# Mixing 96 chunks of filtered spectra: three half-precision products with scales found on the chip, in place of float32 matmuls

## The chip, the cores and the metric

The kernel runs on one core of a Trainium2 chip. The metric is the device time of one execution in microseconds (us), the median of several runs. TensorE is called PE in the profile, VectorE DVE, ScalarE ACT, GpSimd POOL (Pool in the text) and SyncE SP; PEld are TensorE's weight loads, and SPq and POOLq are the queues through which SP and Pool request DMA transfers.

## What is computed

Two layers work on an image of 4 x 128 x 64 x 64: a group norm with an involution convolution, and then, on 4096 tokens of 128 channels, window attention and a spectral filter bank. The part that matters here is the last one, cut from the reference:

```python
def _compute_spectral(u, sigma, phi, Mpp, Mpm):
    U_plus, U_minus = _stu_conv(phi, u, PADDED_SL)     # causal FFT filtering, 16 filters
    s = sigma ** SIGMA_POW
    out = jnp.einsum('btkd,k,kde->bte', U_plus, s, Mpp)
    out = out + jnp.einsum('btkd,k,kde->bte', U_minus, s, Mpm)
    return out
...
for i, frac in enumerate((1, 2, 4, 8)):
    xi = x[:, :T // frac]
    si = _stu(xi, sigma, phi, M_u[i], M_phi_plus[i], M_phi_minus[i])
    si = jnp.pad(si, ((0, 0), (0, T - si.shape[1]), (0, 0)))
    outs.append(si)
```

Every token prefix (whole, half, quarter, eighth) is filtered by 16 filters, and the 2 x 16 results of a token, 128 channels each, are mixed by 32 matrices of 128 x 128 into one row of 128. The autoregressive part (AR) adds three more products.

## The kernel before

The work is done in stages, with a barrier between them. Stage 1 (from about 125 us) is the involution, stage 2 the two layer norms and the attention (from about 557 us). Stage 3 (from about 937 us) adds the AR products and brings the tokens, cut into pieces, into the frequency domain. Stage 4 (from about 1154 us to the end) filters, mixes and transforms back.

**Stage 1** has 16 units. Pool normalizes a strip of the image for each unit (`strip`, L518) and then, as work on the side, builds one of the 16 pairs of mixing matrices: sum and difference of the two raw matrices (L525), a factor for each of four sets (L529), running sums over the sets (L532). The result `mt` has one buffer; SP stores it to the table `mats` in DRAM. PE starts a unit with the reduction of the strip (`reduce`, L564), then transposes windows of it (L587) and multiplies; VectorE copies kernels (L758) and adds results to X (`add`, L768) in eight steps of a unit, r = 0 to 7. Pool's next strip waits for the window transposes of the unit before.

**Stage 3.** PE multiplies the AR parts (L1278) into one of two PSUM buffers, VectorE adds them to X (L1345), 32 times in four batches; then PE transforms pieces (L1299), ScalarE writes the half-precision high halves (L1328), VectorE the low halves (L1348), and SP stores them to `ufreq`. Pool has no work in this stage.

**Stage 4** has 96 chunks of frequencies in four groups (48, 24, 12 and 12 chunks; a group is a set of token segments). A chunk is eight filtering units and eight mixing parts:

- `conv` (L1523) multiplies half-precision spectra (`area`) and filters (`F`) for one unit into the PSUM buffer `psC[par]`, par = unit mod 2.
- The result is copied to the float32 buffer `Y[s]`, s = chunk mod 2: ScalarE copies the even units (L1612), VectorE the odd ones (L1656). The first copy of a chunk waits until the mixing of the chunk two before is through with this `Y[s]` (semaphore `m_used`).
- `mixdown` (L1543) is a part of four float32 matmuls of 256 columns with matrices `M`, added up in `psZ`. ScalarE writes a mixed chunk out (`mixed_out`, L1621).

PE executes in the order in which the program is written. Filtering units and mixing parts alternate, and mixing lags behind: unit 0 of a chunk, part 7 of the chunk two before, unit 1, part 0 of the chunk before, unit 2, part 1, and so on. The first two chunks of a group have units alone; the last two are mixed after the units have ended. Then come transposes (L1556), inverse transforms (L1565) and the addition of the rest (`xo`, L1673), eight to 32 items a group. SP asks for the data of a chunk in 18 requests (L1439, L1442), in a slot that gets free when the units of the chunk two before are done. Pool loads the matrices of the next group (L1476).

## Time and profile before

| what | value |
|---|---|
| time, median of 3 runs | 3086.41 us (3085.33 to 3087.16) |
| the profiled execution, and its span | 3090.75 us, 3089.0 us |
| PE busy | 2751.8 us (89%) |
| PEld busy | 2199.6 us (71%) |
| DVE busy | 1186.3 us (38%) |
| ACT busy | 948.8 us (31%) |
| POOL busy | 344.3 us (11%) |
| L1543, mixing matmuls | 1496.6 us, 6144 passes, 387 ns each |
| L1656 and L1612, copies of `psC` to `Y` | 470.0 us and 392.9 us, 384 each |

The profile shows one execution. Busy times of engines overlap, so they don't add up to the span. A float32 matmul stands as two passes in it. The mean of a line is a mean over all its records; the records overlap a little, so that the distance of two starts tells better what a piece of work takes. A bracket behind a timeline row gives the idle time of that engine before it and whose work ended the wait.

### The profile page before, as it was taken

What the parts mean: (1) busy time and instruction counts of PE and PEld (TensorE: products, weight loads), DVE (VectorE), ACT (ScalarE), POOL (GpSimd) and SP (SyncE); (2) the same over time, 40 slices, a digit from 0 to 9 for tenths busy, and PEclk for the clock granted to TensorE, in tenths of its full rate; (3) what the DMA queues carried; (4) which work ended last, traced back from release to release, by engine and by line L of the source; (5) the groups of instructions that cost most, each with busy time, mean ns of one, the idle gap of its engine ahead of it and who ended that gap; (6) DMA issues with size and microseconds to landing.
All of it is one profiled execution on the core that took longest, in us unless ns stands there. A gap on an engine that the chain in (4) does not pass through costs nothing.

```text
span 3089.0 us, 74414 instructions
## 1 busy us (share of the span) xinstructions
PE 2751.8 (89%) x30969; PEld 2199.6 (71%) x30969; DVE 1186.3 (38%) x1908; ACT 948.8 (31%) x1354; POOL 344.3 (11%) x346
## 2 busy tenths in 40 slices
PE   2398899689958977999999999989999987999998
PEld 1277777556644436888888888878888875777887
DVE  4655455867883342222222222222222212222221
ACT  1033333667761342222222222222222211222221
POOL 1543344023300001000000000020000000000000
PEclk9599999999999998999999999999999998999999
DMA  5111111000001453222222222353333332222111
GB/s 186 34 40 40 45 44 38 2 3 3 3 1 67 170 222 92 65 61 63 63 61 65 60 63 61 64 140 55 52 52 53 52 90 47 41 38 72 24 22 33
DMA packets 139942, 184.43 MB, mean 60 GB/s; under 512 B 37813, under 2 KB 83223, under 8 KB 138519
## 3 DMA queue, kind: packets, MB, share of 16 engines
q1 hardware_dynamic: 134871, 164.53, 20.7%
q0 software_dynamic: 4864, 16.78, 1.7%
q8 instruction: 173, 2.83, 0.4%
q14 instruction: 34, 0.28, 0.0%
HBM read 125.60 MB, written 55.64 MB: 59 GB/s over the span
## 4 chain that ended last, share of the span: by engine, by line
PE 53%; SPq 5%; DMA 3%; issue 1%; DVE 0%; ACT 0%; POOL 0%; DVEq 0%; POOLq 0%
PE psZ L1543 40%; PE psC L1523 10%; SPq L1442 4%; PE psZ L1565 3%; DMA F<-filt 2%; SPq L1439 1%; DMA xo<-spill 1%; PE psT L1556 1%; DVE Y L1656 0%; DMA inv<-dft 0%; ACT Y L1612 0%; POOL area L1498 0%; DVE xo L1673 0%; POOL out_x L1494 0%; ACT zT L1629 0%
## 5 line engine op out<-in xcount | busy, mean ns | idle before, releaser
L1543 PE MATMUL psZ<-Y,M 128*128 128x256 f32 x6144 | 1496.6, 387 | 0.0
L1543 PEld LDWEIGHTS psZ<-Y,M 128*128 128x128 f32 x6144 | 1113.0, 191 | 143.5
L1656 DVE COPY Y<-psC 128x1024 f32<-128x1024 f32 x384 | 470.0, 1224 | 1265.7 <-PE psC L1523 1265.7
L1612 ACT ACTIVATE Y<-psC 128x1024 f32<-128x1024 f32 x384 | 392.9, 1023 | 1311.5 <-PE psC L1523 827.4
L1523 PE MATMUL psC<-F,area 128*128 128x64 f16 (+2 forms) x6144 | 476.3, 221 | 70.1 <-DMA F<-filt 58.5
L1523 PEld LDWEIGHTS psC<-F,area 128*128 128x128 f16 (+1 forms) x6144 | 368.1, 99 | 200.9 <-issue 51.0
L1476 POOL DMA_DIRECT2D M<-mats x16 | 8.7, 547 | 1837.9 <-PE psZ L1543 1537.7
L647 ACT ACTIVATE win<-psX 100x1024 f32<-100x1024 f32 x128 | 131.0, 1023 | 219.8 <-PE psX L587 219.8
L758 DVE COPY wide<-psW 100x1024 f32<-100x1024 f32 x128 | 152.4, 1220 | 57.4 <-PE psW L575 57.1
L587 PE MATMUL psX<-weights,strip 128*100 128x128 f32 x1024 | 144.2, 286 | 24.4 <-issue 13.7
L587 PEld LDWEIGHTS psX<-weights,strip 128*100 128x100 f32 x1024 | 115.8, 135 | 38.1 <-issue 23.9
L575 PE MATMUL psW<-red,taps 98*100 98x64 f16 x2048 | 114.3, 215 | 1.8 <-DVE red L750 1.0
L600 PEld LDWEIGHTS psM<-wide,win 100*32 100x32 f32 x8192 | 85.9, 111 | 35.6 <-issue 31.9
L1565 PE MATMUL psZ<-inv,zT 128*128 128x256 f32 x384 | 96.5, 390 | 15.4 <-DVE xo L1673 14.4
L600 PE MATMUL psM<-wide,win 100*32 100x32 f32 x8192 | 101.4, 200 | 9.5 <-DVE wide L758 5.3
L575 PEld LDWEIGHTS psW<-red,taps 98*100 98x100 f16 x2048 | 105.4, 130 | 5.9 <-DVE red L750 1.3
L1299 PE MATMUL psF<-shared 128*128 128x512 f32 x192 | 89.3, 602 | 11.4 <-DVE shared L1348 11.4
L1010 POOL TENSOR_SCALAR_AFFINE_SELECT shared<-shared 64x1024 f32<-64x1024 f32 x64 | 73.1, 1142 | 224.0 <-ACT shared L1124 221.9
L1278 PE MATMUL psA<-XN,mu 128*128 128x512 f32 (+1 forms) x240 | 89.0, 533 | 8.1 <-DVE mu L1337 8.1
L839 PE MATMUL ln_psB<-weights,shared 128*128 128x128 f32 x256 | 43.9, 298 | 54.6 <-DVE shared L910 43.5
L1673 DVE TENSOR_TENSOR xo<-psZ,xo 128x256 f32<-128x256 f32 x64 | 27.0, 425 | 168.4 <-PE psZ L1565 91.5
L1565 PEld LDWEIGHTS psZ<-inv,zT 128*128 128x128 f32 x384 | 70.3, 196 | 24.2 <-issue 14.8
(197 smaller groups left out, 2107.3 us busy)
## 6 DMA issues: line engine op xcount, KB each, us to landing
area<-ufreq SPq DMA_DIRECT2D x504, 128.0 KB
ufreq<-shared SPq DMA_DIRECT2D x48, 512.0 KB, 3.0
F<-filt SPq DMA_DIRECT2D x576, 24.0 KB
X<-in_x SPq DMA_DIRECT2D x4, 2048.0 KB, 15.3
mats<-mt SPq DMA_DIRECT2D x16, 512.0 KB, 3.3
spill<-X SPq DMA_DIRECT2D x4, 2048.0 KB, 6.3
M<-mats POOLq DMA_DIRECT2D x16, 512.0 KB, 9.1
xo<-spill SPq DMA_DIRECT2D x32, 256.0 KB, 6.0
```

The lines of the kernel that those rows point to most:

```text
L575: last = nc.tensor.matmul(psW[0:WINP, (cl + 1 + g) % 2, at * BLKS:(at + 1) * BLKS], taps[:, g, at], red[:, cl % 2, at * BLKS:(at + 1) * BL ...
L587: last = nc.tensor.transpose(psX[0:WINP, nb * P:(nb + 1) * P], flat[:, nb, 40 * r:40 * r + WINP], ident[:])
L600: last = nc.tensor.matmul(bank[32 * ct:32 * ct + 32, :, r % 2 * 4:r % 2 * 4 + 4, nb * 4:nb * 4 + 4], win[:, r % 2, nb, 32 * ct:32 * ct + 3 ...
L647: nc.scalar.activation(win[:, r % 2].rearrange("p n c -> p (n c)"), psX[0:WINP], ACT.Copy).then_inc(t_out, 1)
L758: nc.vector.tensor_copy(band[:, cl % 2, :, g], src).then_inc(w_out, 1)
L1299: last = nc.tensor.matmul(psF[:, f % 2, half], fwd[:, d * P:(d + 1) * P], uT[:, p % 2, half * CH:(half + 1) * CH], start=True, stop=True)
L1442: sp.dma_start(Fs[row + par:row + g.pieces:2], bass.AP(filt.tensor, at, [[VK * 2, half], [F_BIN, g.bins], [1, run]])).then_inc(u_in[s], 16)
L1523: last = nc.tensor.matmul(psC[:, par, at:at + n], U[:, w, par, b], Fs[:, w, 1 - par:3 - par], start=True, stop=True, skip_group_check=True)
L1543: last = nc.tensor.matmul(psZ[:, s, 0:COLS], M[:, kq], bass.AP(Y, first, [[4 * YH, P], [across, 2], [2 * G2, B * g.bins], [1, G2]]), start ...
L1565: last = nc.tensor.matmul(psZ[:, y % 2, 0:SEG], zT[:, y % 2, d * P:(d + 1) * P], inv[:, d], start=(d == 0), stop=(d == DB - 1), skip_group ...
L1612: nc.scalar.activation(dst, src, ACT.Copy).then_inc(y_out[0], 1)
L1656: nc.vector.tensor_copy(dst, src).then_inc(y_out[1], 1)
```

## The change

The mixing is done with three half-precision products for each float32 product: high half of the matrix by high half of Y, high by low, and low by high. So that the halves lie in the range of half precision, both factors are scaled, with scales that the kernel finds from the largest filter value and the largest matrix value. Five places change.

- Stage 1: after step r = 5 of a unit, VectorE takes the largest element of `mt` (`largest`), and Pool waits for it (`mt_max`) before it writes the next `mt`.
- Stage 3: SP loads the high filter table (96 x 6144, half precision), VectorE reduces it after the first batch of AR adds; two small transposes, some operations on single numbers and a matmul give the three scales on all partitions after the third batch (`scaled`). PE's first piece waits for them.
- Stage 3: Pool scales and splits the matrices in 16 pieces (load from `mats`, three operations on 128 x 1024, store to `mats16`).
- Stage 4: `Y` and `M` are half precision with a high and a low half. ScalarE writes the high half of all eight units of a chunk (L1717 of the new kernel), VectorE the low half of all eight (L1761), and a unit's `psC` buffer is free when the low half is written (`y_lo`). In `Y` the 2 x 64 columns of a filter now lie in rows of 128, so that a copy writes single elements in steps of 256 bytes.
- Stage 4: a mixing part is twelve half-precision matmuls of 256 columns (L1647), read at a step of two elements. The order of columns in `psC` changes with it, and `mixed_out` scales back.

```diff
@@ stage 1, Pool and VectorE
                         if u:
                             pool.wait_ge(mats_out, 16 * u)
+                            pool.wait_ge(mt_max, u)
...
+                    def largest(b, cl):
+                        u = 4 * b + cl
+                        dve.wait_ge(mt_step, (u + 1) * (2 * NE - 1))
+                        nc.vector.tensor_reduce(mmax[:, bass.ds(u, 1)], mt[:].rearrange("p i q c -> p (i q c)"), AX.X, ALU.max,
+                                                apply_absolute_value=True).then_inc(mt_max, 1)
...
+                            if r == 5:
+                                largest(b, cl)
@@ stage 3, SP
+                    sp.dma_start(largest, bass.AP(filt.tensor, 0, [[F_BIN, BINS // 2], [BINS // 2 * F_BIN, 2], [1, F_RI]])).then_inc(range_in, 16)
...
+                    sp.wait_ge(range_in, 16)
@@ stage 3, Pool (new)
+                    load(0)
+                    load(1)
+                    pool.wait_ge(scaled, 1)
+                    for j in range(4 * NE):
+                        s = j % 2
+                        pool.wait_ge(raw_ld[s], 16 * (j // 2 + 1))
+                        if j >= 2:
+                            pool.wait_ge(split_out[s], 16 * (j // 2))
+                        nc.gpsimd.tensor_scalar(m32[:, s], m32[:, s], scales[:, 1:2], None, ALU.mult).then_inc(split_step, 1)
...
+                        nc.gpsimd.tensor_copy(m16[:, s, 0], m32[:, s]).then_inc(split_step, 1)
...
+                        nc.gpsimd.tensor_tensor(m16[:, s, 1], m32[:, s], m16[:, s, 0], ALU.subtract).then_inc(split_step, 1)
...
+                        pool.dma_start(mats16[j // 4, :, :, j % 4 * CUT:(j % 4 + 1) * CUT], m16[:, s]).then_inc(split_out[s], 16)
+                        if j + 2 < 4 * NE:
+                            load(j + 2)
@@ stage 3, TensorE and VectorE
+                        if b == 1:
+                            pe.wait_ge(range_rows, 2)
...
+                        if b == 2:
+                            pe.wait_ge(range_done, 1)
+                            nc.tensor.matmul(psU[:, 2, 0:3], one_row[:], rng[0:1, 5:8], start=True, stop=True).then_inc(scales_mm, 1)
...
+                        else:
+                            pe.wait_ge(scaled, 1)
...
+                        if b == 0:
+                            dve.wait_ge(range_in, 16)
+                            nc.vector.tensor_reduce(rng[0:BINS // 2, 0:1], largest, AX.XY, ALU.max,
+                                                    apply_absolute_value=True).then_inc(range_rows, 1)
@@ stage 4
-                        pe.wait_ge(y_out[par], 1 + 4 * c + wg)
+                        pe.wait_ge(y_lo, 8 * c + u + 1)
...
-                            at = s * 2 * YH + k * COLS
-
-                            first, across = (at, YH + G2) if q == 0 else (at + YH, G2 - YH)
-                            last = nc.tensor.matmul(psZ[:, s, 0:COLS], M[:, kq],
-                                                    bass.AP(Y, first, [[4 * YH, P], [across, 2], [2 * G2, B * g.bins], [1, G2]]),
-                                                    start=(kq == 0), stop=(kq == 2 * NK - 1), skip_group_check=True)
+                            for mh, yh in ((0, 0), (0, 1), (1, 0)):
+                                at = (s * 2 + yh) * 2 * YP + 2 * k * XS
+                                first, across = (at, YP + 1) if q == 0 else (at + YP, 1 - YP)
+                                last = nc.tensor.matmul(psZ[:, s, 0:COLS], M[:, mh, kq],
+                                                        bass.AP(Y, first, [[8 * YP, P], [across, 2], [XS, 2], [2, XS // 2]]),
...
+                        if u == 0:
                             act.wait_ge(m_used, 4 * c + 4)
-                        dst, src = filtered(s, 0, wg)
-                        nc.scalar.activation(dst, src, ACT.Copy).then_inc(y_out[0], 1)
+                        dst, src = filtered(s, 0, u)
+                        nc.scalar.activation(dst, src, ACT.Copy, scale=scales[:, 0:1]).then_inc(y_hi, 1)
...
-                        nc.vector.tensor_copy(dst, src).then_inc(y_out[1], 1)
+                        low, src = filtered(s, 1, u)
+                        high, _ = filtered(s, 0, u)
+                        nc.vector.scalar_tensor_tensor(out=low, in0=src, scalar=scales[:, 0:1], in1=high, op0=ALU.mult,
+                                                       op1=ALU.subtract).then_inc(y_lo, 1)
```

Where the instructions stand, at three places. A row is the program line, the operation, output and inputs, the output's size, and in brackets the semaphores that it waits for. **Pool in stage 1**, one unit: before,

```order
L518 TENSOR_SCALAR strip<-X,dstat 128x32x7 [waits t_mm1]
L518 TENSOR_SCALAR strip<-X,dstat 128x6x320
L518 TENSOR_SCALAR strip<-X,dstat 128x32x7
L525 TENSOR_TENSOR mt<-m_raw 128x4x128 [waits mats_out,raw_in]
L525 TENSOR_TENSOR mt<-m_raw 128x4x128
L529 TENSOR_SCALAR mt<-mt,mix 128x256 [waits raw_used]
L529 TENSOR_SCALAR mt<-mt,mix 128x256 x3
L532 TENSOR_TENSOR mt<-mt 128x256 [waits mt_step] x3
```

and after:

```order
L529 TENSOR_SCALAR strip<-X,dstat 128x32x7 [waits t_mm1]
L529 TENSOR_SCALAR strip<-X,dstat 128x6x320
L529 TENSOR_SCALAR strip<-X,dstat 128x32x7
L537 TENSOR_TENSOR mt<-m_raw 128x4x128 [waits mt_max,mats_out,raw_in]
L537 TENSOR_TENSOR mt<-m_raw 128x4x128
L541 TENSOR_SCALAR mt<-mt,mix 128x256 [waits raw_used]
L541 TENSOR_SCALAR mt<-mt,mix 128x256 x3
L544 TENSOR_TENSOR mt<-mt 128x256 [waits mt_step] x3
```

The order is the same; the first write of `mt` has a wait more, `mt_max`. It is given by **VectorE in stage 1**, here from the last kernel copy of step 4 to step 6 (L780 is the add, L787 the reduction):

```order
L770 COPY wide<-psW 100x64x16 [waits w_mm]
L774 REGISTER_ALU
L780 ISA [waits o_mm1]
L780 SCALAR_TENSOR_TENSOR X<-psM,span_m,X 128x8x32
L780 SCALAR_TENSOR_TENSOR X<-psM,span_m,X 128x8x32 [waits o_half]
L786 REGISTER_ALU
L787 REGISTER_ALU [waits mt_step]
L787 TENSOR_REDUCE mmax<-mt 128x1
L768 REGISTER_ALU
L770 COPY wide<-psW 100x64x16 [waits w_mm]
```

The reduction stands behind the add of step 5 and ahead of the copies of step 6. **PE in stage 4**, around the change of a chunk (unit 0, part 7, unit 1, part 0, unit 2): before,

```order
L1515 ISA [waits u_in1]
L1523 MATMUL psC<-F,area 128x256 [waits y_act]
L1523 MATMUL psC<-F,area 128x256 x3
L1543 MATMUL psZ<-Y,M 128x256 x4
L1523 MATMUL psC<-F,area 128x256 [waits y_dve]
L1523 MATMUL psC<-F,area 128x256 x3
L1531 REGISTER_ALU
L1543 MATMUL psZ<-Y,M 128x256 [waits z_out,m_in0,y_dve,y_act]
L1543 MATMUL psZ<-Y,M 128x256 x3
L1515 REGISTER_ALU
L1523 MATMUL psC<-F,area 128x256 [waits y_act]
L1523 MATMUL psC<-F,area 128x256 x3
```

and after:

```order
L1619 ISA [waits u_in1]
L1627 MATMUL psC<-F,area 128x256 [waits y_lo]
L1627 MATMUL psC<-F,area 128x256 x3
L1647 MATMUL psZ<-Y,M 128x256 x12
L1619 REGISTER_ALU
L1627 MATMUL psC<-F,area 128x256 [waits y_lo]
L1627 MATMUL psC<-F,area 128x256 x3
L1634 REGISTER_ALU
L1647 MATMUL psZ<-Y,M 128x256 [waits m_in0,z_out,y_lo]
L1647 MATMUL psZ<-Y,M 128x256 x11
L1619 REGISTER_ALU
L1627 MATMUL psC<-F,area 128x256 [waits y_lo]
```

The alternation is kept; a part has twelve matmuls, and every unit waits for VectorE's `y_lo`. **ScalarE in stage 4** at the same place: before,

```order
L1610 ISA [waits c_mm]
L1612 ACTIVATE Y<-psC 128x16x64 [waits m_used]
L1616 ISA
L1621 ISA [waits m_used]
L1621 ACTIVATE area<-psZ 128x4x16x2
L1621 ISA
L1621 ACTIVATE area<-psZ 128x4x16x2
L1608 REGISTER_ALU
L1612 ACTIVATE Y<-psC 128x16x64 [waits c_mm]
```

and after:

```order
L1715 ISA [waits c_mm]
L1717 ACTIVATE Y<-psC,scales 128x32x32 [waits m_used]
L1713 REGISTER_ALU
L1717 ACTIVATE Y<-psC,scales 128x32x32 [waits c_mm]
L1721 ISA
L1726 ISA [waits m_used]
L1726 ACTIVATE area<-psZ,scales 128x4x16x2
L1726 ISA
L1726 ACTIVATE area<-psZ,scales 128x4x16x2
L1713 REGISTER_ALU
L1717 ACTIVATE Y<-psC,scales 128x32x32 [waits c_mm]
```

There is a second write of `Y` ahead of `mixed_out`, since ScalarE serves both `psC` buffers; the first still waits for `m_used`.

## Rows read from the trace of the kernel before

**Rows 1.** The line of the page that gives the chain's shares by line
```profile
PE psZ L1543 40%; PE psC L1523 10%; SPq L1442 4%; PE psZ L1565 3%; DMA F<-filt 2%; SPq L1439 1%; DMA xo<-spill 1%; PE psT L1556 1%; DVE Y L1656 0%; DMA inv<-dft 0%; ACT Y L1612 0%; POOL area L1498 0%; DVE xo L1673 0%; POOL out_x L1494 0%; ACT zT L1629 0%
```

**Rows 2.** Windows; stretch, us, busy of each engine (instructions), PEclk, DMA, GB/s
```profile
1183.00:2015.00 832.00, 831.39 (x4576) 700.82 (x4576) 231.00 (x189) 208.86 (x284) 1.59 (x3) 1.00 0.24 63
```

**Rows 3.** Timeline, last stage; start, us, instruction, [idle before <-its releaser]
```profile
1513.44 0.60 PE L1523 MATMUL psC<-F,area 96*128 96x256 f16 x4
1513.88 1.89 PE L1543 MATMUL psZ<-Y,M 128*128 128x256 f32 x8
1515.61 0.60 PE L1523 MATMUL psC<-F,area 96*128 96x256 f16 x4
1515.81 1.02 ACT L1612 ACTIVATE Y<-psC 128x1024 f32<-128x1024 f32 x1 [5.04 <-PE psZ L1543]
```

**Rows 4.** Instructions of line 1543; ns min/median/max, first group and last group
```profile
L1543 PE MATMUL psZ<-Y,M x78: 377/379/382, 1997.3 to 2013.9; 128*128 128x256 f32 x78
L1543 PE MATMUL psZ<-Y,M x76: 387/387/472, 3048.9 to 3066.0; 128*128 128x256 f32 x76
```

**Rows 5.** Timelines, last stage: SP's requests, the second group's end, the third's loads
```profile
1494.71 0.32 SPq L1439 DMA_DIRECT2D area<-ufreq  x1
1497.05 0.33 SPq L1439 DMA_DIRECT2D area<-ufreq  x1
...
2522.15 2.90 PE L1565 MATMUL psZ<-inv,zT 128*128 128x256 f32 x6 [9.99 <-DVE xo L1673]
...
2633.38 0.26 SPq L1439 DMA_DIRECT2D area<-ufreq  x1
...
2656.53 0.64 PE L1523 MATMUL psC<-F,area 128*128 128x64 f16 x16 [2.59 <-DMA F<-filt]
```

**Rows 6.** Groups by line and form; count, busy us, mean ns, idle
```profile
L287 ACT ACTIVATE filt_sb<-psF 96x384 f16<-96x384 f32 x8 | 4.8, 597 | 8.1 <-PE psF L271 8.1
```

**Rows 7.** Timeline of the frequency transform in stage 3
```profile
1096.50 1.22 DVE L1348 TENSOR_TENSOR shared<-psF,shared 128x1024 f16<-128x1024 f32 x1 [1.44 <-ACT shared L1328]
1097.20 1.02 ACT L1328 ACTIVATE shared<-psF 128x1024 f16<-128x1024 f32 x1 [0.73 <-PE psF L1299]
1097.87 1.95 PE L1299 MATMUL psF<-shared 128*128 128x512 f32 x4 [0.71 <-DVE shared L1348]
1098.26 1.22 DVE L1348 TENSOR_TENSOR shared<-psF,shared 128x1024 f16<-128x1024 f32 x1 [0.53 <-ACT shared L1328]
```

**Rows 8.** Timelines of stage 1, all engines
```profile
128.19 3.90 PE L564 MATMUL psW<-strip,wrT 128*96 128x256 f32 x8 [4.88 <-POOL strip L518]
131.91 1.75 PE L587 MATMUL psX<-weights,strip 128*100 128x128 f32 x8
...
151.22 3.86 PE L564 MATMUL psW<-strip,wrT 128*96 128x256 f32 x8
...
285.52 3.85 PE L564 MATMUL psW<-strip,wrT 128*96 128x256 f32 x8
...
302.27 3.60 POOL L518 TENSOR_SCALAR strip<-X,dstat 128x224 f32<-128x224 f32 x3 [12.22 <-PE psX L587]
302.82 0.99 DVE L768 SCALAR_TENSOR_TENSOR X<-psM,span_m,X 128x256 f32 x2
...
312.15 2.34 POOL L532 TENSOR_TENSOR mt<-mt 128x256 f32<-128x256 f32 x3
313.65 1.06 PE L587 MATMUL psX<-weights,strip 128*100 128x128 f32 x8
...
519.64 3.86 PE L564 MATMUL psW<-strip,wrT 128*96 128x256 f32 x8
```

**Rows 9.** Groups by line, then timelines: adds in stage 3, Pool's first step after
```profile
L1184 DVE TENSOR_REDUCE red<-shared 128x16 f32<-128x1024 f32 x32 | 38.8, 1212 | 14.0 <-POOL shared L1010 14.0
...
1012.15 0.69 DVE L1345 TENSOR_TENSOR X<-psA,X 128x512 f32<-128x512 f32 x1 [2.02 <-PE psA L1278]
...
1154.97 2.32 POOL L1476 DMA_DIRECT2D M<-mats  x4 [300.22 <-POOLq L1246]
```

More of the change, by code:

```diff
@@ L1 @@
+import math
 from contextlib import ExitStack
@@ L68 @@
 U_SCALE = 32.0
+Y_SCALE = 65000.0 / (PIECES * P * math.sqrt(P) * U_SCALE * math.sqrt(2.0))
+M_SCALE = 32000.0
 MAGIC = 1.5 * 2.0 ** 23
@@ L122, in program @@
         gate = sb("gate", [P, NE])
+        mmax = sb("mmax", [P, NK])
+        scales = sb("scales", [P, 3])
         stX = ExitStack()
@@ L427, in program @@
             mats_out = sem("mats_out")
+            mt_max = sem("mt_max")
             wr_scaled = sem("wr_scaled")
@@ L1227, in program @@
             ut = shared[:, 2 * PIECE:(2 + RING) * PIECE].bitcast(F16).rearrange("p (s h z) -> p s h z", s=RING, h=2)
+            free = 8 * PIECE + DFT_N
+            largest = shared[0:BINS // 2, free:free + 3072].bitcast(F16).rearrange("p (w z) -> p w z", w=2)
+            m32 = shared[:, free + 3072:free + 5120].rearrange("p (s z) -> p s z", s=2)
+            m16 = shared[:, free + 5120:free + 7168].bitcast(F16).rearrange("p (s h z) -> p s h z", s=2, h=2)
+            rng = sb("rng", [P, 8], on=st3)
             psA = ps("psA3", [P, 2, CH], st3)
@@ L1242, in program @@
             f_stored = [sem(f"f_stored{n}") for n in range(RING)]
+            range_in = sem("range_in")
+            range_rows = sem("range_rows")
+            range_mm = sem("range_mm")
+            range_done = sem("range_done")
+            range_step = sem("range_step")
+            scales_mm = sem("scales_mm")
+            scaled = sem("scaled")
+            raw_ld = [sem("raw_ld0"), sem("raw_ld1")]
+            split_step = sem("split_step")
+            split_out = [sem("split_out0"), sem("split_out1")]
             AG = 2 * NGRP
@@ L1522, in conv @@
                                 at = (wl * B + b) * n
-                                last = nc.tensor.matmul(psC[:, par, at:at + n], U[:, w, par, b], Fs[:, w, 1 - par:3 - par],
+                                last = nc.tensor.matmul(psC[:, par, at:at + n], U[:, w, par, b], Fs[:, w, :, 1 - par:3 - par],
                                                         start=True, stop=True, skip_group_check=True)
@@ L1529, in mixdown @@
                         if part == 0:
-                            for par in range(2):
-                                pe.wait_ge(y_out[par], 1 + 4 * c + 4)
+                            pe.wait_ge(y_lo, 8 * c + 10)
                             pe.wait_ge(z_out, c + 1)
@@ L1617, in mixed_out @@
                         n = B * g.segs
-                        src = psZ[:, s, 0:COLS].rearrange("p (o w x r) -> p o w x r", o=2, w=g.bins, r=2)
+                        src = psZ[:, s, 0:COLS].rearrange("p (o r w x) -> p o w x r", o=2, w=g.bins, r=2)
                         for po in range(2):
@@ L1621, in mixed_out @@
                             last = nc.scalar.activation(bass.AP(area, at, [[20480, P], [2, g.bins], [DFT_N, n], [1, 2]]),
-                                                        src[:, po], ACT.Copy)
+                                                        src[:, po], ACT.Copy, scale=scales[:, 2:3])
                         last.then_inc(z_out, 1)
@@ L1632, in _ @@
                         for s in range(2):
-                            for wg in range(4):
-                                filtered_out(g, 0, s, wg)
+                            for u in range(UNITS):
+                                filtered_out(g, 0, s, u)
                         with act.Fori(1, g.chunks // 2, 1) as j:
@@ L1637, in _ @@
                                 filtered_out(g, j, s, 0)
+                                filtered_out(g, j, s, 1)
                                 mixed_out(g, j - 1, s)
-                                for wg in range(1, 4):
-                                    filtered_out(g, j, s, wg)
+                                for u in range(2, UNITS):
+                                    filtered_out(g, j, s, u)
                         for s in range(2):
```

83 lines of the change are left out of this document (58 added, 25 removed).

## The prediction

> **What bounds the kernel now.** I read the chain that ended last first, then the windows of each stage, then timelines inside them. In the chain the mixing (psZ L1543) holds 40% of the span and the filtering (psC L1523) 10% [rows 1]: both are TensorE, in the last stage. In the stretch of its first and longest group, 48 chunks, TensorE is busy 831.39 of 832 us at a granted clock of 1.00, the upper of its two levels (2.4 GHz), while VectorE has 231.00, ScalarE 208.86 and DMA a share of 0.24 [rows 2]. So there the time is TensorE's instruction list. One step of the list starts at 1513.44 (four half-precision filtering matmuls), goes on at 1513.88 (one mixing part: four float32 matmuls, which the trace shows as eight passes) and repeats at 1515.61 [rows 3]: a filtering unit costs 0.44 and a mixing part 1.73. A chunk is eight of each, 17.4.
>
> **The mixing matmuls.** Four filtering matmuls of 256 half-precision columns, each with weights of its own, take 0.44, 0.11 each; a part becomes twelve of that size, 1.32. They read at a step of four bytes, where the filtering reads runs. The nearest rows on runs are float32 passes: 379 ns in the first group, whose runs are 32 bytes, 387 in the last, whose runs are 8 [rows 4]. Eight more per matmul would be 118, or 1.42. I take 1.36, nearer to the adjacent reads: a part saves 0.37. First group, 48 x 8 parts: 142. Second, 24 chunks: 71. Fourth, 12: 35.5. The third does not wait for TensorE alone: the first request for a chunk went out at 2633.38 and its filtering began at 2656.53, 23 later, after a wait of 2.59 for DMA [rows 5]. A load is asked for only when its slot is free, so a shorter chunk shortens the pair of chunks only in part: of 35.5 I keep 13. While TensorE finishes the last two chunks of groups one and two it is followed by work that waits for output rows anyway (a stall of 9.99 for the adds, xo, at 2522.15 [rows 5]), so ten parts in each save nothing: -7.4. Together +254.
>
> **The evacuation.** Today ScalarE copies even units out of PSUM and VectorE odd ones; afterwards ScalarE writes the high half of every unit, then VectorE the low half, and the buffer is free after both. ScalarE's 128x1024 takes 1.02 [rows 3]. The new form has a scale pointer and writes two bytes at a time at steps of 256 bytes. Its nearest rows are 0.597 for 384 half-precision elements written at steps of four bytes [rows 6], which is 1.59 if all of it scales, and 1.02 for half-precision output in runs (1097.20 [rows 7]); I take 1.25, below the middle, since today's write, in scattered runs of eight bytes, is no slower than one in runs. VectorE's nearest row is 1.22, a subtraction of a half-precision operand with half-precision output [rows 7]; with a scale pointer and scattered operands I take 1.30. The hand-overs are 0.20 from TensorE to ScalarE (1515.61 to 1515.81 [rows 3]), 0.04 from ScalarE to VectorE (1097.20 + 1.02 to 1098.26) and 0.15 from VectorE back (1096.50 + 1.22 to 1097.87) [rows 7]. Chain: 0.20 + 1.25 + 0.04 + 1.30 + 0.15 = 2.94. Inside a chunk this is hidden: between the end of a unit and the start of the next one in its buffer lie two parts and a unit, 3.16, 0.22 more. ScalarE's mixed output (two pieces behind the second unit) fits before the third. SP's requests for a chunk stay hidden: six rounds of 1497.05 - 1494.71 = 2.34 [rows 5] are 14.0, a new chunk 8 x 1.80 + 1.14 = 15.5. The other order of psC's columns and the scale pointer of the mixed output move nothing that is waited for.
>
> At the change of chunk it isn't hidden. The high half of unit 0 must wait until the last part of the chunk two before has read this Y. That part stands right ahead of unit 1 in TensorE's list, and unit 2 needs the buffer of unit 0: between them lie only unit 1 and a part, 0.44 + 1.36 = 1.80. TensorE waits 2.94 - 1.80 = 1.14 at each change. Today the wait is there, too (ScalarE sat idle 5.04 for psZ [rows 3]), but 0.20 + 1.02 + 0.15 is shorter than 0.44 + 1.73. Cost: 46 changes in the first group, 52.4; 22 in the second, whose unit is 0.06 longer, 23.8; ten in the fourth, whose unit is 0.64 [rows 5], 9.5: -86. The first two chunks of a group have filtering units and no mixing yet, so they run at half the chain per unit: another -19 over three groups (the third's lie under its loads).
>
> **The wait in stage 1.** VectorE now takes the largest element of mt in step 5 of each unit, and Pool may not write the next mt before. In Pool's order mt stands between two strips, and TensorE's unit begins with the strip. What was parallel becomes a ring: unit start 285.52 to the end of step 5's add, 302.82 + 0.99 = 303.81, is 18.29 [rows 8]; the reduction 1.21 [rows 9]; mt from 305.87 (the strip's end, 302.27 + 3.60) to 312.15 + 2.34 = 314.49, 8.62 [rows 8]; the next strip 3.60; hand-overs 0.3. Sum 32.0. TensorE idles in each ring, and after such an idle (4.88 before 128.19) eight transposes took 1.75 where they take 1.06 at 313.65 [rows 8]: +0.7, 32.7. Today the fourteen intervals from the second unit's start at 151.22 to the last one's at 519.64 are 368.4, 26.3 each [rows 8]. 14 x 32.7 - 368.4 = 90; with the same wait behind the first unit I take **-92**. Bounds: 82 (no slow restart) and 115 (every instruction of the first 3.9 after an idle as much slower as those eight, and the first unit's wait in full). Nothing else hides it: PE, DVE and ACT all stand in the ring.
>
> **Stage 3.** VectorE's new reduction of the filter table, 96x6144, costs 6144 x 1.21/1024 = 7.3 [rows 9] in the middle of the AR adds. TensorE works on for two PSUM buffers, 2.71 each (an add of 0.69 after an idle of 2.02 [rows 9]): a stall of 2 to 7, I take 4. The small reductions, transposes and the table's 1.2 MB load beside the spill: 2 (0 to 5). Pool's new loop splits the matrices in 16 pieces of three operations on 1024 elements. Per operation its rows give 3.60 for the strip's 2368 elements, so 1.56, and 2.34 for three adds of 256, so 3.1 [rows 8]: 75 to 150 for the loop. It starts after the third of four rounds of adds (the 24th of 32 is at 1012.15) and those stalls, near 1018, and the last stage's first step on Pool, today at 1154.97 after 300.22 idle [rows 9], must wait for it: hidden, or over by up to 14. I take 2. Stage 3: **-8** (-2 to -26).
>
> **Sum.** 254 - 86 - 19 = +149 in the last stage; 149 - 92 - 8 = +49. The sum is made against the profiled execution, 3090.75, which is 4.3 above the median of the runs, 3086.41; against the median it gives 3037. Bounds by the uncertain terms: part 1.32 instead of 1.36 gives 23 more and 1.42 some 35 less; ScalarE 1.02 gives 18 more; stage 1 +10 to -23; stage 3 +6 to -18. As these don't fall together, the case reaches from 2990 to 3085.
>
> **Rival 1, slower: the evacuation becomes the bound.** If two-byte writes at wide steps are slow, every tenth of a microsecond on the chain costs 8 us (78 changes) until the 0.22 inside a chunk is gone; from there each of the four pairs of units pays, 38 us per tenth. The gain of 49 is gone at +0.30, so the point is high and low half together at 2.85 instead of 2.55. With ScalarE at 1.59 the time is 3037 + 18 + 46 = 3100; with both engines at 1.6, 3219. For it speaks the 0.597 [rows 6]. Against it: ScalarE's write to Y today, in pieces of eight bytes, takes 1.02 [rows 3], as its write in runs does [rows 7].
> The Trainium skill, "SBUF — State Buffer", section "Door 1: The DMA port swizzle", states 16-byte lines and a penalty for accesses that don't fall at least twice in a line; each write of the new evacuation would be alone in its line, so by it this rival would hold, and the page gives no price. One row agrees for TensorE's reads: L564, whose elements lie far apart, takes 3.85 for eight passes of 256, 0.48 each [rows 8], against 0.379. No row shows it for ScalarE's or VectorE's writes.
>
> **Rival 2, slower: the change doesn't do what it says.** Three half-precision products cost what one float32 product costs, since twelve weight loads per part are no longer hidden behind short matmuls. At 0.15 per matmul a part is 1.84; instead of 254 saved, some 75 are lost, and the changes and starts still cost about 75: near 3335. Against it stands that the filtering's four matmuls, with weights for each, need only 0.44 [rows 3].
> The Trainium skill, "TensorE: Matmul & The Clock Gate", section "The mechanism", says that weight loads overlap running matmuls only in other row groups. The mixing uses all rows, so by that rule this rival would hold; the 0.44 speaks against it.
>
> **Rival 3, faster: the ring in stage 1 closes early.** If mt's maximum is taken long before Pool needs it, only the last stage counts: 3037 - 92 = 2945. Against it stands the order: step 5 lies 18.29 behind the unit's start.
>
> **How the numbers follow.** Forecast 0.72, rival 1 0.12, rival 2 0.07, rival 3 0.09. The range reaches from rival 3 to just below rival 1's first price: 2940 to 3095, leaving out rival 2, most of rival 1 and the forecast's tails. A measurement of this kernel tells 0.2% (6 us) from no change. Faster: nine tenths of the forecast and rival 3, 0.74; within: 0.04; slower: rivals 1 and 2 and the forecast's end, 0.22.
>
> **What the profile afterwards would show.** Right: mixing parts of 1.32 to 1.42 between filtering units; one TensorE idle of about 1.1 per chunk, ended by VectorE's write of Y; ScalarE 1.1 to 1.4 and VectorE 1.2 to 1.4 per unit; unit starts of stage 1 about 32 apart, with Pool idle before mt until VectorE's reduction. Wrong: TensorE idle before most filtering units (rival 1), parts near 1.8 without idle (rival 2), stage 1 as long as today (rival 3), or a stage 4 that begins late because Pool still splits matrices.

## The result

The changed kernel takes 6104.78 us (median of 4 runs, 6102.75 to 6110.2), the kernel before 3085.87 beside it: a ratio of 1.978, 95% interval 1.975 to 1.981. It is about twice as long; 3037 was forecast, with a range from 2940 to 3095. The profiled execution of the changed kernel is 6104.09, its span 6102.3.

Where the time lies is read off two starts and the end. These are the AR matmuls and the matmuls of the filtering units, in the kernel before (lines 1278 and 1523) and in the changed one (1343 and 1627); the times behind the durations are the first and the last start of each.

```profile
L1278 PE MATMUL psA<-XN,mu x240: 385/610/796, 944.8 to 1033.2; 128*128 128x512 f32 x72, 128*128 128x256 f32 x48
L1523 PE MATMUL psC<-F,area x6144: 189/219/421, 1173.7 to 3048.8; 128*128 128x64 f16 x99, 96*128 96x256 f16 x50, 128*128 128x128 f16 x50
```

```profile
L1343 PE MATMUL psA<-XN,mu x240: 385/611/1055, 1027.5 to 1121.4; 128*128 128x512 f32 x72, 128*128 128x256 f32 x48
L1627 PE MATMUL psC<-F,area x6144: 192/242/421, 1264.4 to 6056.7; 128*128 128x64 f16 x99, 96*128 96x256 f16 x50, 128*128 128x128 f16 x50
```

| stretch | before | after | difference | forecast |
|---|---|---|---|---|
| to the first AR matmul (stages 1 and 2) | 944.8 | 1027.5 | +82.7 | +92 |
| from there to the first unit (stage 3) | 228.9 | 236.9 | +8.0 | +8 |
| from there to the end (stage 4) | 1915.3 | 4837.9 | +2922.6 | -149 |

Two of the three stretches came out about as worked out. All of the error is in the last stage. The chain that ended last (the page's line of shares, then two groups of the page: count | busy us, mean ns | idle time before) names the new bound:

```profile
DVE Y L1761 35%; ACT Y L1717 30%; PE psC L1627 6%; PE psZ L1647 4%; PE psZ L1670 1%; SPq L1546 0%; PE psT L1661 0%; DMA xo<-spill 0%; DMA F<-filt 0%; SPq L1543 0%; DMA inv<-dft 0%; POOL area L1602 0%; ACT zT L1734 0%; ACT area L1726 0%; DVE xo L1779 0%
...
L1761 DVE SCALAR_TENSOR_TENSOR Y<-psC,scales,Y 128x1024 f16<-128x1024 f32 x768 | 4071.6, 5320 | 620.4 <-ACT Y L1717 606.2
L1717 ACT ACTIVATE Y<-psC,scales 128x1024 f16<-128x1024 f32 x768 | 3993.9, 5279 | 655.5 <-PE psC L1627 359.1
```

Where the mixing stood in [rows 1], there stand the two evacuations, the writes of the high and the low half out of PSUM. ScalarE takes 5.279 us for a unit's high half and VectorE 5.320 for the low half; 1.25 and 1.30 had been taken. The window and the timeline of the first group show the same (columns as in [rows 2] and [rows 3]):

```profile
2000.00:3000.00 1000.00, 531.09 (x2638) 334.23 (x2636) 874.04 (x165) 864.79 (x205) 0.00 (x0) 0.66 0.08 22
```

```profile
2010.82 1.04 PE L1627 MATMUL psC<-F,area 96*128 96x256 f16 x4 [4.63 <-DVE Y L1761]
2011.64 2.77 PE L1647 MATMUL psZ<-Y,M 128*128 128x256 f16 x12
2011.89 10.68 ACT L1717 ACTIVATE Y<-psC,scales 128x1024 f16<-128x1024 f32 x2 [1.27 <-PE psC L1627]
2015.73 1.03 PE L1627 MATMUL psC<-F,area 96*128 96x256 f16 x4 [1.32 <-DVE Y L1761]
2016.56 2.77 PE L1647 MATMUL psZ<-Y,M 128*128 128x256 f16 x12
2016.73 10.88 DVE L1761 SCALAR_TENSOR_TENSOR Y<-psC,scales,Y 128x1024 f16<-128x1024 f32 x2 [1.06 <-ACT Y L1717]
...
2037.58 10.31 ACT L1717 ACTIVATE Y<-psC,scales 128x1024 f16<-128x1024 f32 x2 [3.54 <-PE psZ L1647]
```

TensorE waits before every unit for VectorE's write of Y, the sign that the prediction had named for rival 1. The two evacuating engines are busy 87 and 86% of the time. TensorE's granted clock is 0.66 in this stretch, against 1.00 in [rows 2]: between the waits some parts run at the upper level (2.4 GHz), where a part stands with 1.52, and many at the lower (1.2 GHz), where it stands with 2.77. The lower clock is a consequence of the waits: in runs_of_64 below, where most of them are gone, 700 us of the same group (1300 to 2000) have 1.00. It isn't quite free, since at a change of chunk ScalarE waits for the part that frees its Y (3.54 at 2037.58), and that part takes longer at the lower clock. What this adds to the time wasn't measured.

### The profile page after: what moved, and what is told of

Read it like the earlier page. It is cut to its first block, busy times and chain, and to the rows that moved or that the text cites. A ratio compares the mean times of both kernels' runs of the same rounds, so it can differ in the third digit from the quotient of the medians.

```text
span 6102.3 us, 82376 instructions
## 1 busy us (share of the span) xinstructions
PE 3445.2 (56%) x34045; PEld 2355.5 (39%) x34045; DVE 4813.1 (79%) x2320; ACT 4551.2 (75%) x1738; POOL 463.7 (8%) x426
## 4 chain that ended last, share of the span: by engine, by line
DVE 35%; ACT 31%; PE 12%; issue 1%; SPq 0%; DMA 0%; POOL 0%; ACTq 0%; DVEq 0%
DVE Y L1761 35%; ACT Y L1717 30%; PE psC L1627 6%; PE psZ L1647 4%; PE psZ L1670 1%; SPq L1546 0%; PE psT L1661 0%; DMA xo<-spill 0%; DMA F<-filt 0%; SPq L1543 0%; DMA inv<-dft 0%; POOL area L1602 0%; ACT zT L1734 0%; ACT area L1726 0%; DVE xo L1779 0%
## 5 line engine op out<-in xcount | busy, mean ns | idle before, releaser
L1761 DVE SCALAR_TENSOR_TENSOR Y<-psC,scales,Y 128x1024 f16<-128x1024 f32 x768 | 4071.6, 5320 | 620.4 <-ACT Y L1717 606.2
L1717 ACT ACTIVATE Y<-psC,scales 128x1024 f16<-128x1024 f32 x768 | 3993.9, 5279 | 655.5 <-PE psC L1627 359.1
L1627 PE MATMUL psC<-F,area 128*128 128x64 f16 (+2 forms) x6144 | 698.4, 277 | 2293.8 <-DVE Y L1761 2262.7
L1647 PE MATMUL psZ<-Y,M 128*128 128x256 f16 x9216 | 1867.9, 379 | 27.6 <-DVE Y L1761 27.6
L1627 PEld LDWEIGHTS psC<-F,area 128*128 128x128 f16 (+1 forms) x6144 | 427.2, 121 | 2646.2 <-DVE Y L1761 2555.6
L1647 PEld LDWEIGHTS psZ<-Y,M 128*128 128x128 f16 x9216 | 1204.0, 133 | 491.5 <-DVE Y L1761 28.9
L762 DVE SCALAR_TENSOR_TENSOR red<-psW,bred_n,red 32x1024 f16<-32x1024 f32 x16 | 20.5, 1282 | 218.1 <-ACT red L653 218.1
L1726 ACT ACTIVATE area<-psZ,scales 128x128 f32 (+1 forms) x192 | 93.2, 572 | 70.0 <-PE psZ L1647 70.0
L576 PE MATMUL psW<-strip,wrT 128*96 128x256 f32 x128 | 62.7, 646 | 87.7 <-POOL strip L529 87.7
L1449 DVE TENSOR_TENSOR shared<-psF,shared 128x1024 f16<-128x1024 f32 x48 | 58.8, 1225 | 57.5 <-ACT shared L1402 57.5
```

The lines of the kernel that those rows point to most:

```text
L576: last = nc.tensor.matmul(psW[0:3 * CR, cl % 2, m * 4 * BLKS:(m + 1) * 4 * BLKS], wrT[:], src, start=True, stop=True, skip_group_check=True)
L1627: last = nc.tensor.matmul(psC[:, par, at:at + n], U[:, w, par, b], Fs[:, w, :, 1 - par:3 - par], start=True, stop=True, skip_group_check=True)
L1647: last = nc.tensor.matmul(psZ[:, s, 0:COLS], M[:, mh, kq], bass.AP(Y, first, [[8 * YP, P], [across, 2], [XS, 2], [2, XS // 2]]), start=(kq ...
L1717: nc.scalar.activation(dst, src, ACT.Copy, scale=scales[:, 0:1]).then_inc(y_hi, 1)
L1726: last = nc.scalar.activation(bass.AP(area, at, [[20480, P], [2, g.bins], [DFT_N, n], [1, 2]]), src[:, po], ACT.Copy, scale=scales[:, 2:3])
L1761: nc.vector.scalar_tensor_tensor(out=low, in0=src, scalar=scales[:, 0:1], in1=high, op0=ALU.mult, op1=ALU.subtract).then_inc(y_lo, 1)
```

## The experiments

**What does a write cost?** The theory is rival 1's mechanism at another price: single half-precision elements at wide steps. The rivals were the step's being a power of two, the two engines blocking each other, and the scale pointer or half precision as such. The first run measures writes by themselves, appended to the kernel before. A form is a line such as these (1024 elements per partition; the lists hold step and count, in elements):

```diff
+    nc.scalar.activation(bass.AP(d16, 0, [[8192, P], [1, 32], [128, 32]]), bass.AP(psBench, 0, [[1024, P], [32, 32], [1, 32]]), ACT.Copy)   # single elements, 256 bytes
+    nc.scalar.activation(bass.AP(d16, 0, [[8192, P], [128, 32], [1, 32]]), bass.AP(psBench, 0, [[1024, P], [1, 32], [32, 32]]), ACT.Copy)   # runs of 64 bytes
```

> The kernel before, with a list of single writes appended after its last stage: ScalarE copies and VectorE copies of 1024 elements per partition out of PSUM, each form three times, alone on the chip: half precision and float32, in runs, and as single elements at steps of 4 to 264 bytes, pairs and fours of half-precision elements at 256 bytes, float32 at 16 and 256 bytes; then two forms on both engines at once. Theory A (a single element on its own at a wide step is what costs): the form of the changed kernel, half precision at 256 bytes, takes 5.2 to 5.3 us on ScalarE alone, runs of 64 bytes read from PSUM in another order take 1.0 to 1.3, and the cost appears at some step between 4 and 256 bytes; 264 bytes is as slow as 256. Theory B (a step that is a power of two hits one bank again and again): 264 bytes is fast, near 1.1. Theory C (the two engines block each other): alone the form takes 1.1 to 1.6, and 5 only where both write at once. Theory D (the pointer for the scale, or half precision as such): the form with pointer in runs is slow as well, or float32 at 256 bytes is fast while half precision in runs is slow.

This run, like pairs_on_scalar and runs_on_scalar_only below, is a single execution.

The timeline on ScalarE, each form three times; start, us for all three, line. In this order: half precision in one run (1704), single half-precision elements at 4, 8, 16, 64, 128, 256 and 264 bytes (1707 to 1725), single float32 elements at 16 and 256 bytes, pairs of half-precision elements (4 bytes) at 256 bytes (1734), runs of 64 bytes (1743), and with a scale pointer one run (1746) and single elements at 256 bytes (1749):

```profile
3099.66 3.13 ACT L1704 ACTIVATE d<-psBench 128x1024 f16<-128x1024 f32 x3
3102.82 3.97 ACT L1707 ACTIVATE d<-psBench 128x1024 f16<-128x1024 f32 x3
3106.82 7.36 ACT L1710 ACTIVATE d<-psBench 128x1024 f16<-128x1024 f32 x3
3114.22 14.14 ACT L1713 ACTIVATE d<-psBench 128x1024 f16<-128x1024 f32 x3
3128.39 13.88 ACT L1716 ACTIVATE d<-psBench 128x1024 f16<-128x1024 f32 x3
3142.30 14.22 ACT L1719 ACTIVATE d<-psBench 128x1024 f16<-128x1024 f32 x3
3156.56 14.23 ACT L1722 ACTIVATE d<-psBench 128x1024 f16<-128x1024 f32 x3
3170.82 14.03 ACT L1725 ACTIVATE d<-psBench 128x1024 f16<-128x1024 f32 x3
3184.88 5.95 ACT L1728 ACTIVATE d<-psBench 128x1024 f32<-128x1024 f32 x3
3190.86 5.70 ACT L1731 ACTIVATE d<-psBench 128x1024 f32<-128x1024 f32 x3
3196.60 3.14 ACT L1734 ACTIVATE d<-psBench 128x1024 f16<-128x1024 f32 x3
...
3206.10 3.13 ACT L1743 ACTIVATE d<-psBench 128x1024 f16<-128x1024 f32 x3
3209.26 3.40 ACT L1746 ACTIVATE d<-psBench,bench_one 128x1024 f16<-128x1024 f32 x3
3212.70 14.50 ACT L1749 ACTIVATE d<-psBench,bench_one 128x1024 f16<-128x1024 f32 x3
```

Per write: 1.04 in one run, 1.32 at a step of 4 bytes, 2.45 at 8 bytes, 4.71 at 16, and from there on flat, 4.74 at 256. The step's being a power of two does nothing (264 bytes: 4.68), and the pointer adds 0.09. A pair of elements at the same 256 bytes costs no more than in a run (1.05), float32 elements there 1.90. So it is neither half precision nor the wide step alone. Two things come together: an element is written without the neighbour in its four bytes, and few such elements lie in the same 16 bytes. At steps of 4, 8 and 16 bytes there are four, two and one of them, and the price nearly doubles each time; beyond 16 bytes it stays. VectorE's part of the same run: single elements at 256 bytes (1779), pairs (1791), then the subtraction with a second operand: all in runs (1803), that operand read at 256 bytes (1806), the output written at 256 bytes (1809), both (1812); last the two engines at once, four single-element writes each:

```profile
3292.27 14.20 DVE L1779 CAST d<-psBench 128x1024 f16<-128x1024 f32 x3
...
3332.20 3.75 DVE L1791 CAST d<-psBench 128x1024 f16<-128x1024 f32 x3
...
3347.30 3.92 DVE L1803 SCALAR_TENSOR_TENSOR d<-psBench,bench_one,e 128x1024 f16<-128x1024 f32 x3
3351.26 5.84 DVE L1806 SCALAR_TENSOR_TENSOR d<-psBench,bench_one,e 128x1024 f16<-128x1024 f32 x3
3357.14 14.38 DVE L1809 SCALAR_TENSOR_TENSOR d<-psBench,bench_one,e 128x1024 f16<-128x1024 f32 x3
3371.55 15.14 DVE L1812 SCALAR_TENSOR_TENSOR d<-psBench,bench_one,e 128x1024 f16<-128x1024 f32 x3
...
3395.31 21.19 ACT L1824 ACTIVATE e<-psBench,bench_one 128x1024 f16<-128x1024 f32 x4 [164.67 <-PEq L1754]
3395.33 20.77 DVE L1832 CAST d<-psOther 128x1024 f16<-128x1024 f32 x4 [0.52 <-PEq L1754]
```

VectorE pays the same: 4.73 for single elements, 1.25 for pairs. Reading single elements at 256 bytes is dearer as well, but far less (1.95 against 1.31). With both engines writing, each takes 5.2 to 5.3 in place of 4.7 to 4.8, close to the 5.279 and 5.320 of the changed kernel. What the engines cost each other is a tenth of the price.

**The same elements in another order.** The writes are turned into runs, in the changed kernel, by one edit in `filtered`, which both engines use:

```diff
-                    src = psC[:, par].rearrange("p (x z) -> p x z", z=2 * NK)
-                    return Y[:, s, half, par, :, wg * per:(wg + 1) * per].rearrange("p z x -> p x z"), src
+                    src = psC[:, par].rearrange("p (x z) -> p z x", z=2 * NK)
+                    return Y[:, s, half, par, :, wg * per:(wg + 1) * per], src
```

> The changed kernel with one edit: the two evacuations go through the same elements in another order, so that they write runs of 32 half-precision elements (64 bytes) and read PSUM at a step of 128 bytes. If wide single writes are what costs (theory A), ScalarE takes 1.05 to 1.4 and VectorE 1.2 to 1.4 per unit, the mixing part 1.32 to 1.42, one TensorE idle of about 1.1 per chunk remains, and the time is what the prediction's sum says without rival 1: 3037, from 2990 to 3085. If the engines were slow for another reason (theories C and D), or if reading PSUM at steps costs as much as writing at steps, the time stays above 5000.

Measured: 3007.31 (3000.25 to 3016.98), beside 3079.61 for the kernel before on that chip, ratio 0.976 (0.974 to 0.979). Undoing the wide writes alone takes away 3097 us. Reading PSUM at steps of 128 bytes costs nothing: in the table the runs of 64 bytes, which read so, take 1.04 as the one run does (lines 1743 and 1704). The timeline around a change of chunk shows the stage as it had been forecast:

```profile
1600.65 0.60 PE L1627 MATMUL psC<-F,area 96*128 96x256 f16 x4
1600.85 2.12 ACT L1717 ACTIVATE Y<-psC,scales 128x1024 f16<-128x1024 f32 x2 [2.05 <-PE psZ L1647]
1601.09 1.53 PE L1647 MATMUL psZ<-Y,M 128*128 128x256 f16 x12
1602.00 2.48 DVE L1761 SCALAR_TENSOR_TENSOR Y<-psC,scales,Y 128x1024 f16<-128x1024 f32 x2 [1.88 <-ACT Y L1717]
...
1603.34 0.61 PE L1627 MATMUL psC<-F,area 96*128 96x256 f16 x4 [0.72 <-DVE Y L1761]
...
1605.59 1.53 PE L1647 MATMUL psZ<-Y,M 128*128 128x256 f16 x12
...
1606.95 0.60 PE L1627 MATMUL psC<-F,area 96*128 96x256 f16 x4
```

A part is 1.36 (1605.59 to 1606.95), as taken. The chain from unit 1's start, when the last part has just ended, to unit 2 is 2.69 (1600.65 to 1603.34), where 2.94 had been taken; a unit and a part before it, 1.80, leave a wait of 0.89 for 1.14.

**Which engine, and which property of the write?** Two looks. In the first ScalarE writes pairs at steps of 256 bytes, VectorE runs; in the second ScalarE writes runs and VectorE keeps its single elements.

```diff
@@ pairs_on_scalar: ScalarE's view (VectorE's as in runs_of_64)
+                        return (dst.rearrange("p z (x r) -> p x z r", r=2),
+                                psC[:, par].rearrange("p (x r z) -> p x z r", r=2, z=2 * NK))
@@ runs_on_scalar_only: VectorE's view as in the changed kernel, ScalarE's
+                        return dst, src.rearrange("p x z -> p z x")
```

> As runs_of_64, but ScalarE writes pairs of neighbouring half-precision elements (4 bytes) at steps of 256 bytes, so that every pair lies in a line far from the last one, 512 such steps per unit. Theory A1 (what costs is a half-precision element written without its neighbour in the same four bytes): ScalarE stays at 1.05 to 1.15 and the time at that of runs_of_64, 3000 to 3017. Theory A2 (what costs is each step to a distant line, whatever lies there): ScalarE takes half of what 1024 such steps cost, about 2.5, the chain grows by 1.4, and by rival 1's own prices the time is 18 + 1.2 x 380 = 470 longer, near 3480.

> The changed kernel, but only ScalarE writes runs of 64 bytes; VectorE's low half keeps its single elements at steps of 256 bytes. If each engine's price is its own, VectorE (5.0 without ScalarE beside it) is alone the bound: 768 units of 5.1 are 3917, with the group ends near 4050 for the last stage, and the time is near 5310. If the two engines' writes mainly slowed each other, VectorE falls to 1.3 to 2.5 and the time below 4000.

Groups by line, ScalarE with the pairs, then VectorE with its single elements beside ScalarE's runs; last eight records of VectorE in the second run's timeline:

```profile
L1721 ACT ACTIVATE Y<-psC,scales 128x1024 f16<-128x1024 f32 x768 | 882.5, 1162 | 654.0 <-PE psC L1627 413.6 <-PE psZ L1647 239.2
```

```profile
L1764 DVE SCALAR_TENSOR_TENSOR Y<-psC,scales,Y 128x1024 f16<-128x1024 f32 x768 | 3659.6, 5162 | 34.0 <-ACT Y L1720 32.6
```

```profile
2002.84 38.44 DVE L1764 SCALAR_TENSOR_TENSOR Y<-psC,scales,Y 128x1024 f16<-128x1024 f32 x8
```

Pairs: 1.162 per unit and 3013.94 us, the time of the runs within what their executions differ by. So 512 steps of 256 bytes, with a pair at each, cost no more than runs, and theory A2's 2.5 is out. Distance has a smaller price of its own: a float32 element takes 1.86 ns at steps of 256 bytes (1.90 us for 1024) and 1.02 in a run (line 1701 of the table's run, 1.04 us). A pair doesn't show it, since two elements take about as long in a run, and a single half-precision element takes 4.6. Theory A1's wording is too wide as well, since the table's single elements at 4 bytes have no neighbour either and take 1.32. With VectorE alone at single elements the time is 5111.06, where 5310 was expected: eight records take 38.44, 4.8 each, a little less than the 5.05 of the table (1812), and they are the whole bound (VectorE sat idle 34.0 us in all before them). Without ScalarE's single elements beside it VectorE got faster by a tenth at most. So VectorE's half of the evacuation alone makes the kernel two thirds longer than before.

**The ring in stage 1.** The maximum of `mt` in step 0 or step 2 of a unit in place of step 5, on top of runs_of_64:

```diff
-                            if r == 5:
+                            if r == 0:      # runs_and_early_max; r == 2 in runs_and_max_in_step_2
                                 largest(b, cl)
```

> As runs_of_64, and the maximum of mt is taken in step 0 of a unit in place of step 5. If the ring through step 5, the reduction, mt and the strip is what made stage 1 longer, the stage's units come back to about 25 us and the AR matmuls start about 82 us earlier than with step 5: near 2955 if runs_of_64 is at 3037. If the longer stage came from the reduction's own time on VectorE (16 times 1.2 = 19 us), no more than 20 of the 82 us can change by moving it, and the time stays within 20 us of runs_of_64.

> As runs_and_early_max, with the maximum in step 2 in place of step 0. In runs_and_early_max the AR matmuls start at 964, 19 us later than before the change, though the ring is open. If these 19 us are the reduction's own time on VectorE (16 x 1.2), step 2 gives the same within 4 us, 960 to 968. If they are the place (in step 0 it delays Pool's mt by 4 us in most units and lies in front of the low half of the next unit), step 2 gives another value: up to 19 less if it falls into a gap of VectorE, or more, if the ring closes again (unit start to step 2 is about 8, then 1.2, 8.6 and 3.6: 21.5 of 24.4, so I expect it open).

> The same kernel as runs_and_max_in_step_2, beside the next one on one chip. If its AR matmuls start 16 us earlier than with step 0 because of the place, it is 10 to 16 us faster than the next one in the medians; if the 16 us came with one slow execution, the two are within 5.

> The same kernel as runs_and_early_max. AR matmuls at 960 to 966 again if the place in step 0 costs 16 us; at 946 to 952 if its first profile showed a disturbed execution.

The changed kernel's stage 1 shows the ring as it was drawn: Pool waits for the reduction before `mt`, then the strip, then TensorE's unit start, at intervals of about 32 us (two timelines, Pool and TensorE):

```profile
203.01 2.50 POOL L537 TENSOR_TENSOR mt<-m_raw 128x512 f32<-128x512 f32 x2 [19.80 <-DVE mmax L787]
...
211.63 3.44 POOL L529 TENSOR_SCALAR strip<-X,dstat 128x224 f32<-128x224 f32 x3
```

```profile
183.34 3.93 PE L576 MATMUL psW<-strip,wrT 128*96 128x256 f32 x8 [7.31 <-POOL strip L529]
215.21 3.93 PE L576 MATMUL psW<-strip,wrT 128*96 128x256 f32 x8 [7.30 <-POOL strip L529]
```

With the earlier maximum TensorE no longer waits for the strip, but for the first unit's as in [rows 8]. Here are the AR matmuls and TensorE's waits for the strip from 125 to 560 us (us in all, times, longest); AR with step 5 (runs_of_64) and step 0 (max_in_step_0_again), the waits with step 5 (runs_of_64) and step 2 (max_in_step_2_again):

```profile
L1343 PE MATMUL psA<-XN,mu x240: 385/610/1055, 1026.6 to 1120.6; 128*128 128x512 f32 x72, 128*128 128x256 f32 x48
L1343 PE MATMUL psA<-XN,mu x240: 385/611/1222, 951.5 to 1044.5; 128*128 128x512 f32 x72, 128*128 128x256 f32 x48
```

```profile
PE psW L576 <- POOL strip L529: 72.8, 11, 7.3
PE psW L576 <- POOL strip L529: 4.9, 1, 4.9
```

runs_and_early_max takes 2934.08 (ratio 0.952, 0.950 to 0.955), 73 less than runs_of_64. Its AR matmuls began at 964.1 in the profiled execution and those of step 2 at 948.3. (runs_and_max_in_step_2 took 2931.64, the median of two.) Repeated side by side, step 0 and step 2 give 951.5 and 950.4, and 2940.29 and 2937.29 us: no difference between the two places is seen, and the 16 us were one execution. So the ring, not the reduction's own time, was the loss: some 75 of the 82 us come back (1026.6 to 951; 73 in the medians). Whether the rest stays isn't shown, since one start scatters by more: the first two stages of the kernel before end at 944.8 in its own trace and at 933.4 in that of write_table.

**The hand-over of a chunk.** Each evacuation is cut in halves, so that VectorE starts while ScalarE writes the second half:

```diff
+                        for h in range(2):
+                            dst, src = filtered(s, 0, u, h)
+                            nc.scalar.activation(dst, src, ACT.Copy, scale=scales[:, 0:1]).then_inc(y_hi, 1)
...
+                        for h in range(2):
+                            dve.wait_ge(y_hi, 2 * (UNITS * c + u) + h + 1)
```

> As runs_and_max_in_step_2, with every evacuation cut in two halves of 512 elements on both engines, so that VectorE starts on the first half while ScalarE writes the second. In runs_of_64 TensorE waits 0.89 at each change of chunk, since the chain from unit 0 to its free buffer is 2.69 there. If this wait is what is left of the hand-over that the prediction counted, the chain becomes 0.20 + 0.62 + 0.05 + two halves of 0.68 + 0.15 = 2.4, the wait 0.6, and 78 changes and the groups' first chunks give 25 to 30 us: near 2903. If the wait hangs on something else (the mixed output that stands behind unit 1 on ScalarE, or the loads), it stays at 0.9 and the time within 8 us of runs_and_max_in_step_2.

Measured: 2920.06 (2916.76 to 2929.28), ratio 0.947 (0.944 to 0.950), 17 less than step 2 beside it. At the change the wait is 0.59: the unit at 1503.52 follows the part at 1501.57 by 1.95, less the part's 1.36 (timeline):

```profile
1501.13 0.60 PE L1627 MATMUL psC<-F,area 96*128 96x256 f16 x4
1501.57 1.53 PE L1647 MATMUL psZ<-Y,M 128*128 128x256 f16 x12
1503.52 0.61 PE L1627 MATMUL psC<-F,area 96*128 96x256 f16 x4 [0.42 <-DVE Y L1764]
```

The wait fell to what was expected; of the 25 to 30 us, 17 arrived. The traces show where the rest went: ahead of the filtering units TensorE's waits for VectorE fell by 28.9 us (86.8 in max_in_step_2_again, 57.9 here), and its waits for the loads of F rose by 10.0 (88.6 to 98.6). This version is the fastest of the study.

## Why the prediction was wrong, step by step

**The evacuation** is the step that failed, by the size of one term. The prediction wrote that ScalarE's new form "writes two bytes at a time at steps of 256 bytes" and bounded it by "0.597 for 384 half-precision elements written at steps of four bytes [rows 6], which is 1.59 if all of it scales". It measured 5.279, and 5.320 for VectorE in place of 1.30. The row had the right element size and the wrong step: at 4 bytes the price is 1.32, at 8 it is 2.45 and at 16 or more 4.7, so that the upper end of the bound held a price for four elements in every 16 bytes, and in the change each is alone in them. The other argument, that today's scattered write "in pieces of eight bytes" costs nothing, was taken for evidence on steps; the run with pairs shows that it is evidence on pieces: written in four bytes at a step of 256 the elements take no longer than in runs, in two they do. VectorE's 1.30 came from a row in runs, with no upper bound at all.

**Rival 1** had the mechanism, the place and the slope. With its own prices, 18 us and then 380 us for each whole microsecond past 0.22, a sum of 10.60 for high and low half (8.05 more than 2.55) gives 3037 + 18 + 7.83 x 380 = 6030; measured were 6105. That it comes so close is partly luck, since the prices stand for a TensorE at the upper clock, and it ran at 0.66 in this stage's first group. Rival 1 got a chance of 0.12 and the range ended below it, since both its prices stopped at 1.6. The sentence on the Trainium skill ("SBUF — State Buffer", "Door 1: The DMA port swizzle") pointed to it: each write would be alone in its line. The table agrees with the Trainium skill there that single elements far apart are dear, and its price is flat from 16 bytes on. It does not agree with the measure of two accesses per 16-byte line: at a step of 8 bytes two elements lie in every line and the write takes 2.45, while a pair at every 256 bytes, also two elements in a line, takes 1.05.

**The mixing matmuls** were right: 1.36 per part, and rival 2 (weight loads not hidden) fell. The Trainium skill's rule ("TensorE: Matmul & The Clock Gate", "The mechanism") that weight loads overlap only in other row groups doesn't describe this kernel: twelve matmuls with weights of their own on all rows take 0.113 each. The same section of the Trainium skill also lets a load into the background weight buffer go ahead; which of the two happens here no run shows.

**The change of chunk** was right in kind, 0.89 for 1.14, since without the wide writes ScalarE takes 1.11 and VectorE 1.28. The last stage of runs_of_64 is 1752.1 long (1263.1 to 3015.2), 163 less than before, where 149 was forecast. Part of the gain went to the loads of F, whose wait ahead of the units grew from 58.5 to 91.6 us (the groups of before and of runs_of_64; the last figures are the idle time and what ended most of it):

```profile
L1523 PE MATMUL psC<-F,area 128*128 128x64 f16 (+2 forms) x6144 | 476.3, 221 | 70.1 <-DMA F<-filt 58.5
```

```profile
L1627 PE MATMUL psC<-F,area 128*128 128x64 f16 (+2 forms) x6144 | 486.8, 224 | 180.3 <-DMA F<-filt 91.6
```

For the third group the prediction had kept room for that. For the others it wrote that "SP's requests for a chunk stay hidden". In the first group that held; in the second TensorE waited for F at eleven pairs of chunks of runs_of_64, 1.4 to 2.1 each (1.51 at 2120.73), 20 us that the sum put at nothing.

**Stage 1** was right: 32 us per unit for 32.7, and +82.7 for +92, near the lower of its two bounds. That the ring is the cause is shown by the earlier maximum. **Stage 3** was right to the microsecond, +8.0, and that is partly luck. The AR matmuls took 93.9 for 88.4, 5.5 more where 4 + 2 had been taken. Pool's splitting, for which 2 had been taken, was hidden: its first step of the last stage (1243.13) came 121.7 us after the last AR matmul, as before the change (1154.97, 121.8). The other 2.5 us came after that step, and their cause is open. The other kernels with the same stage 3 take 4 to 8 us more than before.

So the sum without the failed term would have held: runs_of_64 is 72 us faster than before beside it, where 49 was forecast. By the profiled executions 14 of the rest are the last stage's and some 10 those of the stages before it (89 us lost for 100).

## What to carry to other kernels

When a change moves a write to another layout, look at the innermost step of its output in bytes, and bound its price by a row with the same element size and the same step; a row with a smaller step is no bound. Two-byte results are best written in pairs or runs. The layout need not change for it: the order in which an instruction goes through the elements can be chosen for its output, since reading PSUM at a step of 128 bytes cost nothing here. A step on the side (a maximum, a check) that reads a buffer with one copy belongs right behind its making and not late in the consumer's loop, or it closes a ring between engines that ran in parallel.

## What was not expected of the hardware

A write of 1024 half-precision elements per partition out of PSUM takes 4.6 ns per element, on ScalarE and VectorE alike, when the elements are written one by one at steps of 16 bytes or more; up to 264 bytes it doesn't matter how far. At 8 bytes it is 2.4 ns and at 4 bytes 1.3. In pairs that fill four bytes, at a step of 256, the whole write takes 1.05 us on ScalarE and 1.25 on VectorE, as in runs; a float32 element at 256 bytes takes 1.9 ns. Steps between 8 and 16 bytes weren't tried, and what the memory does in that time no run here shows. Both engines writing single elements at once slow each other by a tenth only.
